# A decoder layer on one core: earlier FFN-attention scores, a gate from the untransposing product, a router on unnormed rows, masks by select

### What does this kernel compute?

```python
x = _layernorm(x + attn(x, W1, b1, Wp, bp))           # causal, 16 heads of 8
x = _layernorm(x + xattn(ctx, x, ...))                # 16 heads of 64, keys: 512 context + 256 own rows
x = _layernorm(x + ffn(x, ...))
# ffn:
h = rmsnorm(x, ln1_w)
q, k, v = h @ Wq + bq, h @ Wk + bk, h @ Wv + bv       # 16 query heads, 4 key heads, rope + rmsnorm on q, k
out = softmax(causal(q k^T / sqrt(8))) v
gate = sigmoid(out @ Wg + bg)                         # per head, Wg is 8 x 8
x = x + (out * gate) @ Wo + bo
h2 = rmsnorm(x, ln2_w)
top1 = argmax(h2 @ Wr + br)                           # one of 8 experts per token
u1, u2 = split(h2 @ W1[e] + b1[e]); y = (u1 * sigmoid(u2)) @ W2[e] + b2[e]
x = x + y[top1]
```

### Which lines change?

- Opening: the mask product (`low`) in front of each round of transposed self-attention scores goes away. GpSimd zeroes the masked part of the probabilities after the exp with a select, and the values products wait for that select. Eight products on a cleared tile are added in the opening.
- End of cross attention: the first element's FFN scores are put between the last three values products. Its key blocks are made by one multiplication with a 0/1 column pattern instead of a memset and four copies.
- Gate: the transposes back to token rows become products with a matrix that holds the identity and Wg (and bg on the row sums), so that output and gate logits come out together. The transposes and the product of the gate alone go away, and the gate is taken tile by tile. ACT copies half of the values.
- Router: its logits are taken from the transposed, unnormed rows (scaled by ln2_w), and the row factor is applied to the logits.
- Experts and end: another order of products; the value of the third tile is chosen as that of the fourth was, by eight multiply-adds from PSUM, and no longer by masked copies and a reduction.

The core of the diff:

```diff
@@ GpSimd
+            def sa_causal(r, hf):
+                blocks = 8 if ROUNDS[r][1] == 0 else 4
+                p = a1.pt[r % 3][:, 1024 * hf:1024 * hf + 1024].rearrange("p (n w) -> p n w", n=blocks)[:, :, 0:P]
+                pool.wait_ge(a1.s_E, 2 * r + hf + 1)
+                pool.affine_select(out=p, in_=p, compare_op=ALU.is_ge, fill=0.0, base=0,
+                                   pattern=[[0, blocks], [1, P]], channel_multiplier=-1).then_inc(s_po, 1)
+            for r in range(len(ROUNDS)):
+                sa_causal(r, 0)
+                sa_causal(r, 1)
...
@@ PE, self-attention
-                    pe.matmul(ps[:, j, :].rearrange("p (n w) -> p n w", n=n)[:, :, 0:P], idR,
-                              low.unsqueeze(1).to_broadcast([P, n, P]), start=True, stop=False,
-                              skip_group_check=True)
...
-            pe.wait_ge(a.s_E, 2 * (3 * b + 2 + half))
+            if a is a1:
+                pe.wait_ge(s_po, 5 + 2 * (3 * b + 2 + half))
+            else:
+                pe.wait_ge(a.s_E, 2 * (3 * b + 2 + half))
...
+            def cleared_products(n, bk):
+                for _ in range(n):
+                    pe.matmul(bank(bk, 0, 2 * P), warm[:, 0:P], warm[:, :], start=True, stop=True)
...
+            cleared_products(3, 0)
...
                 pe_scores(pe, a1, r)
                 if r == 0:
+                    pe.wait_ge(a1.s_q_ev, 2)
+                    cleared_products(3, 5)
                     ctx_transposes(0)
+                if r == 1:
+                    cleared_products(2, 5)
@@ PE, gate
+        def pe_untranspose_gate(pe, b):
+            pe.wait_ge(a2.s_ots, b + 1)
+            pe.wait_ge(s_g["ots_act"], b + 1)
+            for i in range(2):
+                for g in range(4):
+                    c = 512 * (g // 2) + 256 * (g % 2) + P * i
+                    last = pe.matmul(ps[:, 4 + i, P * g:P * g + P], a2.ots[:, c:c + P], wG[:, G_WG:G_WG + P],
+                                     start=(g == 0), stop=True, skip_group_check=True)
+                last.then_inc(a2.s_OT, 1)
@@ PE, order behind the cross attention
             x_last_turns(NS - 2)
-            x_values(NS - 3)
-            x_last_turns(NS - 1)
-            x_values(NS - 2)
-            pe_stacks(pe, a2, 0, 2, 4, x_copied(NS - 1, 4))
-            x_values(NS - 1)
-            x_output(1, 7, range(0, 6))
-            x_output(1, 7, range(6, NP))
...
+            pe.wait_ge(s_ex, 2 * NS)
+            pe_stacks(pe, a2, 0, 2, 0)
+            x_values(NS - 3)
             pe_scores_shared(pe, a2, 0)
+            x_values(NS - 2)
             pe_scores_shared(pe, a2, 1)
+            x_last_turns(NS - 1)
             pe_scores_shared(pe, a2, 2)
-            f_x2T(1, 6)
-            pe.wait_ge(s_xadd, 2)
-            f_qkv(1, 7)
+            pe.wait_ge(*x_copied(NS - 1, 6))
+            x_output(1, 6, range(0, 6))
+            x_values(NS - 1)
+            x_output(1, 6, range(6, NP))
             pe_maxrows(pe, a2, 0, 4)
             pe_scoresT_shared(pe, a2, 0)
+            f_x2T(1, 7)
+            pe.wait_ge(s_xadd, 2)
+            f_qkv(1, 6)
...
-            pe_untranspose(pe, a2, 0)
-            f_OtT(0)
+            pe_untranspose_gate(pe, 0)
...
-            f_gate(0)
...
             f_wo(0)
+            f_x3T(0)
             pe_scoresT_shared(pe, a2, 5)
+            f_logits(0)
+            f_h2T(0)
             pe_values(pe, a2, 1, 0)
-            f_h2T(0)
-            f_logits(0)
@@ DVE, key blocks, gate, router
-                for j in range(4):
-                    s = slice(32 * j, 32 * j + 32)
-                    k0 = 1024 * b + 256 * j
-                    V.tensor_copy(a2.kst[s, k0:k0 + 256], ps[s, bk, 0:256]).then_inc(a2.s_k_ev, 1)
+                V.tensor_tensor(a2.kst[:, 1024 * b:1024 * b + 1024].rearrange("p (j t) -> p j t", j=4),
+                                bank(bk, 0, 256).unsqueeze(1).to_broadcast([P, 4, 256]),
+                                blk[:, :].unsqueeze(2).to_broadcast([P, 4, 256]), ALU.mult).then_inc(a2.s_k_ev, 1)
...
-            def f_gated(b):
+            def f_gated(b, i):
+                t = 2 * b + i
+                o = og[:, 2 * P * t:2 * P * t + P]
+                e = og[:, 2 * P * t + P:2 * P * t + 2 * P]
+                dve.wait_ge(g["e"], t + 1)
+                n = v(V.tensor_scalar(e, e, 1.0, None, ALU.add))
                 need(n)
+                n = v(V.reciprocal(e, e))
                 need(n)
+                V.tensor_tensor(o, o, e, ALU.mult).then_inc(g["gated"], 1)
...
+                for i in range(2):
+                    t = 2 * b + i
+                    n = v(V.scalar_tensor_tensor(out=lg[:, 8 * t:8 * t + 8], in0=bank(7, 8 * i, 8 * i + 8),
+                                                 scalar=st[:, 84 + t:85 + t], in1=wG[:, G_BR:G_BR + NE],
+                                                 op0=ALU.mult, op1=ALU.add))
@@ DVE, order behind the cross attention
             x_norm_last(NS - 1)
+            f_key_blocks(0, 0)
             x_copy(NS - 2, 5)
             x_copy(NS - 2, 4)
-            f_low(0)
+            dve_max(dve, a2, 0, v, need)
+            dve_max(dve, a2, 1, v, need)
             x_copy(NS - 1, 5)
             x_copy(NS - 1, 4)
-            f_key_blocks(0, 4)
-            x_add(1, 7)
+            dve_max(dve, a2, 2, v, need)
+            x_add(1, 6)
             dve.wait_ge(s_xadd, 2)
             ln_stats(5, xs, 2, 4)
-            dve_max(dve, a2, 0, v, need)
-            dve_max(dve, a2, 1, v, need)
+            dve_maxrows(dve, a2, 0, 4)
             ln_apply(5, xs, xs, s_xn, 2, 4)
-            dve_max(dve, a2, 2, v, need)
...
@@ DVE, end
             act_low(3)
-            n = choose(2)
-            need(n)
-            n = choose_last(3, n)
-            need(n)
+            choose_last(2)
+            choose_last(3)
             ln_stats(7, xs, 2, 4)
@@ host, gate matrix
-    for h in range(H):
-        wg[HD * h:HD * h + HD, HD * h:HD * h + HD] = a["L0_ffn_Wg"]
+    for j in range(4):
+        o = 32 * j
+        wg[o:o + HD + 1, o:o + HD + 1] = np.eye(HD + 1, dtype=f32)
+        wg[o:o + HD, o + 16:o + 16 + HD] = a["L0_ffn_Wg"]
+        wg[o + HD, o + 16:o + 16 + HD] = a["L0_ffn_bg"]
```

More of the change, by code:

```diff
@@ L36 @@
 A_XT, A_W1, A_B1, A_WP, A_BP, A_N = 0, 512, 896, 1280, 1408, 1536
[L37 to L38 removed]
+G_QKV, G_BQKV, G_ROPE, G_QN, G_WG, G_WO, G_BO, G_WR, G_BR, G_RK, G_N = (
+    0, 192, 384, 416, 576, 704, 832, 960, 968, 976, 984)
 C_G1, C_B1, C_G2, C_B2, C_L1, C_L2, C_E5, C_E6 = range(8)
@@ L159, in decoder_layer @@
         hs = at("head_squares", 320, F, e2 + 6 * KB)
+        blk = at("key_block", 4, F, 11872)
+        og = at("o_and_gate", NT * 2 * P, F, f2 + 12 * KB)
         ssq = st[:, 44:84]
@@ L235, in x_bank @@
         def x_bank(s):
-            return {NS - 3: 0, NS - 2: 1, NS - 1: 0}.get(s, 7)
+            return 7
         def x_copied(s, bk):
@@ L257, in v_bank_before @@
             return max((m for m in range(n) if V_BANKS[m] == V_BANKS[n]), default=None)
+        ROUNDS = [(b, kind) for b in range(B) for kind in range(3)]
         block = ctx.enter_context(nc.Block())
@@ L329, in _ @@
             kv_low(s_khi, 0, s_klo)
+            def sa_causal(r, hf):
[7 more added lines that the diff above has]
+                sa_causal(r, 1)
+            pool.memset(blk[:, :], 1.0).then_inc(s_c0, 1)
+            pool.wait_ge(s_c0, 3)
+            pool.affine_select(out=blk[:, :], in_=blk[:, :], compare_op=ALU.is_ge, fill=0.0,
+                               base=0, pattern=[[-32, 4]], channel_multiplier=1).then_inc(s_c0, 1)
+            pool.wait_ge(s_c0, 4)
+            pool.affine_select(out=blk[:, :], in_=blk[:, :], compare_op=ALU.is_ge, fill=0.0,
+                               base=31, pattern=[[32, 4]], channel_multiplier=-1).then_inc(s_c0, 1)
             rope = wG[:, G_ROPE:G_ROPE + 32].rearrange("p (t k d) -> p t k d", t=2, k=2)
@@ L401, in _ @@
                     f_swapped(0, (s - 26,))
-            f_k_low(0)
+                if s == 30:
+                    f_k_low(0)
             pool.wait_ge(s_S, 2 * NS)
-            pool.memset(a2.kst[:, :].bitcast(F), 0.0).then_inc(s_zero, 1)
             for e in range(6):
@@ L510, in pe_scoresT @@
             for quads in ((0, 1), (2, 3)) if r < 3 else ((0, 1, 2, 3),):
-                for j in quads:
-                    if j % 2 == 0:
-                        pe.wait_ge(*free_scoresT(a, r, j // 2))
-                    pe.matmul(ps[:, j, :].rearrange("p (n w) -> p n w", n=n)[:, :, 0:P], idR,
-                              low.unsqueeze(1).to_broadcast([P, n, P]), start=True, stop=False,
-                              skip_group_check=True)
+                for j in quads[::2]:
+                    pe.wait_ge(*free_scoresT(a, r, j // 2))
                 for m in range(n):
@@ L523, in pe_scoresT @@
                         last = pe.matmul(ps[:, j, w * m:w * m + w], a.kst[s, k0:k0 + P], a.qst[s, q0:q0 + w],
```

(202 more changed lines are left out.)

39 lines of the change are left out of this document (12 added, 27 removed), and 2 rows, old and new, of the table s_g.

### What did one profiled run look like?

The page is one execution under the profiler, slowest core; times in us unless marked ns, Lnnn a source line. Parts: engine busy times, 40 slices in busy tenths (PEclk is TensorE's granted clock), DMA queues, the critical chain, the costliest instruction groups (busy, mean ns, idle before and its releaser), DMA issues.

```text
span 335.0 us, 7710 instructions
## 1 busy us (share of the span) xinstructions
PE 302.4 (90%) x3082; PEld 240.2 (72%) x3082; DVE 239.4 (71%) x440; ACT 194.7 (58%) x433; POOL 147.0 (44%) x140
## 2 busy tenths in 40 slices
PE   8789999998998999999999999698788779999991
PEld 5667776676687899888988888595555557767760
DVE  5967643788859888888588788928556654567766
ACT  1757685867567877877478889511560462245140
POOL 5500100000049999899758787990158003315000
PEclk9979999999999999999999999989997996999997
DMA  7400000000000000038000000000000000000000
GB/s 263 176 2 0 1 2 3 0 2 0 2 0 2 2 4 3 2 102 348 2 4 2 2 2 2 3 2 3 0 2 0 0 2 0 0 2 0 0 17 17
DMA packets 1924, 8.16 MB, mean 24 GB/s; under 512 B 345, under 2 KB 601, under 8 KB 1633
## 3 DMA queue, kind: packets, MB, share of 16 engines
q1 hardware_dynamic: 1600, 7.14, 5.6%
q10 hardware_dynamic: 288, 0.53, 0.5%
HBM read 7.41 MB, written 0.26 MB: 23 GB/s over the span
## 4 chain that ended last, share of the span: by engine, by line
PE 70%; DVE 16%; ACT 8%; issue 3%; DMA 2%; DVEq 0%; SPq 0%; ACTq 0%
PE ps L1009 13%; PE ps L905 9%; PE ps L892 7%; DVE stats L648 4%; PE ps L894 4%; PE ps L690 3%; PE ps L593 3%; PE ps L1153 3%; PE ps L692 3%; PE ps L691 3%; PE ps L1155 2%; PE ps L1154 2%; PE ps L1029 2%; DMA ctx_tok<-d_ctx 2%; PE ps L437 2%
## 5 line engine op out<-in xcount | busy, mean ns | idle before, releaser
L363 POOL TENSOR_TENSOR probs<-probs,rc 128x768 f32<-128x768 f32 x62 | 89.7, 1467 | 79.0 <-DVE rc L1965 78.9
L1950 DVE TENSOR_REDUCE negmax<-ps 128x1 f32<-128x768 f32 x64 | 59.0, 954 | 17.1 <-PE ps L894 16.7
L1489 ACT ACTIVATE probs<-ps,negmax 128x768 f32<-128x768 f32 x64 | 57.3, 898 | 19.7 <-DVE negmax L1950 19.4
L905 PE MATMUL ps<-ident,probs 64*128 64x64 f32 x768 | 58.8, 225 | 2.0 <-DVE probsT L1959 2.0
L905 PEld LDWEIGHTS ps<-ident,probs 64*128 64x128 f32 x768 | 53.1, 138 | 4.7 <-issue 2.4
L1009 PE MATMUL ps<-probsT,vc 128*64 128x128 f32 x512 | 35.8, 283 | 0.7 <-ACT ot L1521 0.7
L1959 DVE COPY probsT<-ps 128x512 f32<-128x512 f32 x56 | 36.1, 680 | 0.3 <-PE ps L905 0.3
L648 DVE TENSOR_REDUCE stats<-ps 128x4 f32<-128x1024 f32 (+1 forms) x24 | 28.1, 1217 | 8.0 <-PE ps L490 5.4
L892 PE MATMUL ps<-kc_hi,q_hi 64*128 64x512 f32 x64 | 31.2, 487 | 1.3 <-ACT probs L1489 1.3
L1009 PEld LDWEIGHTS ps<-probsT,vc 128*64 128x64 f32 x512 | 27.9, 138 | 5.7 <-issue 3.0
L418 POOL TENSOR_TENSOR xm_lo<-mask_rows,h2T_lo 128x512 fp32r<-128x512 f32 x8 | 11.4, 1439 | 38.9 <-ACT mask_rows L1628 38.9
(11 more groups left out here) (272 smaller groups left out, 753.4 us busy)
## 6 DMA issues: line engine op xcount, KB each, us to landing
w_raw<-d_we SPq DMA_DIRECT2D x1, 2048.0 KB, 8.6
w_raw<-d_we SPq DMA_DIRECT2D x1, 1024.0 KB, 10.5
wA<-d_a SPq DMA_DIRECT2D x1, 768.0 KB, 4.4
wG<-d_g SPq DMA_DIRECT2D x1, 556.0 KB, 11.4
ctx_tok<-d_ctx SPq DMA_DIRECT2D x1, 512.0 KB, 7.1
wkv_raw<-d_wkv ACTq DMA_DIRECT2D x1, 512.0 KB, 7.5
wkv_raw<-d_wkv SPq DMA_DIRECT2D x1, 512.0 KB, 8.1
xq_w<-d_wq SPq DMA_DIRECT2D x1, 512.0 KB, 8.7
```

Source lines behind the costliest of these rows:

```text
L363: pool.tensor_tensor(p, p, rc[:, k:k + 1].to_broadcast([P, KT * P]), ALU.mult).then_inc(s_done, 1)
L905: return pe.transpose(out, pr[rows, (slot * KT + kt) * P:(slot * KT + kt + 1) * P], ident[rows, rows])
L1489: A.activation(pr[:, slot * 768:slot * 768 + 768], ps[:, 2 * u:2 * u + 2, :].rearrange("p a b -> p (a b)")[:, 0:768], ACT.Exp, bias=negmax ...
L1950: V.tensor_reduce(negmax[:, k:k + 1], ps[:, 2 * u:2 * u + 2, :].rearrange("p a b -> p (a b)")[:, 0:768], X, ALU.max, negate=True).then_inc ...
```

### What were the times without the change?

| | us |
|---|---|
| median of 3 runs (lowest to highest) | 335.28 (333.55 to 335.88) |
| the profiled execution, its own time | 336.84 |
| its span in the trace | 335.0 |
| PE busy / PEld busy | 302.4 / 240.2 |
| DVE / ACT / POOL busy | 239.4 / 194.7 / 147.0 |
| mean granted TensorE clock | 0.968 |

### What was expected?

PE was taken to bound most of the opening and be nearly always busy in the unchanged cross steps; gains 2.5 + 4 + 3 + 1 = 10.5 us take 335.28 to about 325.0 us, range 318.5 to 331.5.

### Did it help?

New time over old: 0.9669, so faster.

| | before | after |
|---|---|---|
| median (lowest to highest), us | 334.41 (332.12 to 335.88) | 323.06 (322.66 to 323.60) |
| span of the profiled execution | 335.0 | 321.4 |
| PE / DVE / ACT / POOL busy | 302.4 / 239.4 / 194.7 / 147.0 | 294.7 / 237.8 / 192.9 / 156.8 |
| mean granted clock | 0.968 | 0.980 |

The median before holds one more run, made beside the new kernel. The ratio of the times is 0.9669 with a 95% interval of 0.9625 to 0.9714: 11.1 us less, 9.6 to 12.5. The two traces differ by more, 13.6 us, because the profiled execution of the kernel before was one of the longer ones (336.84 us).

A forecast was written before the change was run, and what follows sets the result against it.

The forecast's parts named there:

- Early scores: End of cross attention: the first element's row maxima, 4.53 us on the chain, mostly move between the last values; 4 us.
- Opening: Self-attention, 26 to 70 us: mask products gone 4 us, added products 1 us against, selects 0.5 us against; net 2.5 us.
- FFN attention and router: FFN attention: output transposes' 1.29 us wait goes, gate reciprocal is cut in two, router skips waiting for normed rows; 3 us.
- End: End of kernel: the 1.99 us reduction gives way to multiply-adds that can run during the last products; 1 us.
- The way to a slower kernel: GpSimd selects cost 2.39 us per 1024 columns, delay both elements' values; new queue waits eat the rest; about 340 us, slower 0.04.
- The low clock that the forecast expected at the start of the experts: From 280 us on PE is full at granted clock 0.70; an earlier start is kept, reordered products bring little.

### Why was the prediction right?

The forecast was 325.0 us with a range of 318.5 to 331.5, from a sum of 10.5 us in four terms; 323.06 us was measured, 11.1 us less than before by the ratio. The main cause is work taken from the chain of waits in two places, together 7.0 of the 11.1 us. The first element's FFN scores and row maxima now run beside the last cross values (3.9 us), and the self-attention lost its mask products (3.1 us). Undoing the parts one by one and together adds up: with the added products taken out the kernel took 1.2 us more, with the mask products back 3.1, with the old order behind the cross attention 3.9, and the end, by its trace, is worth 0.6. These are 8.8 us, and with all four undone it took 8.6 us more. The single terms are looser than that (95% intervals 0.1 to 2.3, 0.3 to 4.9 and 3.0 to 5.1 us for the first three), so it is partly luck that the sums agree so closely. The total of the forecast also came out nearer than its terms: the opening gave 1.8 us more than forecast, the FFN attention and router 0.7 less and the end 0.4 less.

- **Early scores, forecast 4 us, measured 3.9.** The forecast read that the maxima of 4.53 us stood in one piece on the chain while DVE had been busy for only 4.51 of the 10 us around their start (220 to 230 us, which hold the first 1.8 us of the maxima, so that DVE was idler still). With scores, maxima and the second element's input work put back in their old order the kernel took 326.98 us against 323.06, and the 4.53 us stood on the chain again. The step held.
- **Opening, forecast 2.5 us net, measured 4.3.** This is the term that was mis-sized. The forecast gave 4 of the 5.9 us for the mask products, less 0.5 for the selects; 3.1 us came (2.9 in the traces at an equal clock), because ACT's exps and copies took over the chain as soon as PE was relieved (the two exps of a round, 1.94 us, then the copies, 0.98 us, stand where the masks stood). That is near enough. The added products on a cleared tile were booked as a cost of 1 us. They bring 1.2 us by the kernel's time, and 2.1 us by the end of the opening in the traces: without them the nine context value products behind them ran at 0.43 us each (the first 0.77), with them at 0.23. The forecast had the granted clock of later stretches in view and did not look at that of the opening, where it was 0.79 from 19.7 to 27.9 us before and 1.00 in the changed kernel up to 26.2 us.
- **FFN attention and router, forecast 3 us, measured 2.3 (1.0 to 3.5)**, as the difference of the kernel with the other four parts undone (331.66 us) to the kernel before; the key blocks and the order of the experts are in it. One step of this term was wrong. The forecast tied the wait of 1.29 us ahead of the second element's scores to the transposes of the output, and had it go with them. Those scores wait for all four copies of the element's key blocks too, and in the kernel before DVE made the copies only behind the norm:

```profile
249.97 1.77 DVE L2057 CAST ga_kst<-ps 32x256 fp32r<-32x256 f32 x4
...
251.84 0.77 PE L548 MATMUL ps<-const_r 128*128 128x512 f32 x1 [1.29 <-issue]
```

  The copies ended at 251.74 us and PE started at 251.84. After the change one multiplication makes the blocks, ahead of the norm:

```profile
239.33 1.22 DVE L2109 TENSOR_TENSOR ga_kst<-ps,key_block 128x1024 fp32r<-128x1024 f32 x1 [1.19 <-PE ps L481]
```

  It ends at 240.55 us, before PE is through with the products ahead of the scores, and the wait is gone. So the wait went with the key blocks, which the forecast did not count; it was the right gain for another reason. That is read from the two traces; no run put the copies back alone. The scores now follow the first element's values after 3.0 us instead of 4.6. The next step, from those scores to the transposes with the maxima, takes 8.6 us instead of 10.0: before the change its first products ran at the lower clock (0.60 from 252 to 256 us, 0.43 us each), after it at 0.23 us. The reciprocal of the gate, cut in two as forecast, is off the chain: its halves run at 249.84 and 251.88 us, beside PE's products.
- **End, forecast 1 us, measured 0.6** in the trace. The multiply-adds of the third tile do run beside the last products, from 312.35 us on, as forecast. But DVE then has the sixteen of both tiles in one run, up to 316.9 us, and is itself the chain; the masked copies on ACT (1.15 us) and the reduction (2.00 us) that went away had been followed by the fourth tile's eight alone. That is the step that left 0.6 of the forecast 1 us.
- **The way to a slower kernel** was that the selects cost as much as a two-input pass and hold back the values. It did not come: one of 1024 columns took 1.10 us and not 2.39, the values products waited 1.3 us for them in all, and the kernel with the masks instead of the selects was the slower one (326.15 us).

The low clock that the forecast expected at the start of the experts, 0.70 from 280 to 290 us, went away there, and a deeper one came up in another place. After the change DVE takes the second element's maxima in one run of 6.93 us. PE is busy for 5.81 of the 8.70 us around it, and then the clock is low:

```profile
241.00:249.70 8.70, 5.81 (x25) 3.64 (x23) 8.38 (x12) 0.62 (x2) 8.05 (x9) 1.00 0.00 0
249.70:256.85 7.15, 6.26 (x22) 4.95 (x23) 3.66 (x8) 2.87 (x4) 0.00 (x0) 0.56 0.00 0
```

There the gain fell from 12.1 to 8.6 us, as the transposed scores took 0.43 us each, and it came back to 11.5 and 13.8 us in the experts, which now start at full clock (1.00 from 270 to 280 us, against 0.69 from 280.9 to 288.9 before). How much of the gain the two stretches cost or gave back was not tried by itself.

### What carries over to other kernels?

Look for a reduction that stands in one piece on the chain while its engine was half idle just before; if what it needs is ready, put it among the last steps of the stage before. When work is moved ahead in a queue, ask what PE has left to do beside the wait that stays: against an order that keeps other products in the gap the move was worth 3.9 us, and against one that leaves PE idle there 7.6 us. Undo a part with everything that came with it, or the leftover order is measured too. Before a wait is booked on the work beside it, look for the operation that ends just ahead of its end: here it was four copies on DVE and not the transposes in front of it on PE.

### What did the runs show of the hardware?

- A few idle stretches of PE cost more than their own time. Where PE had 0.97 us of work in 2.94 us, the granted clock was 0.51 for the 6.7 us behind and the products took 0.43 instead of 0.24 us. With eight added products that compute nothing the clock was 1.00 from 18.8 to 26.2 us (without them 0.65 from 19.7 to 27.9), and the kernel was 1.2 us faster. The Trainium skill, "TensorE: Matmul & The Clock Gate", section "What's actually happening", says that the throttled clock is the default and that activity releases it; the two traces agree.
- The same kernel is granted other clocks in other executions, and its time follows. The four runs with the mask products back took 323.52, 325.68, 326.63 and 326.83 us at mean granted clocks of 0.998, 0.987, 0.978 and 0.979. Differences of under 1 us between two kernels need several runs of each.
- A select over one input on GpSimd took 1.10 us for 1024 columns and 0.64 us for 512.
